# Sixteen of 98 node tiles summed from gathered rows instead of dense count matrices

### Which function is being tuned?

```python
def _lightgcn_layer(x, src, dst, num_nodes):
    msgs = x[src]
    summed = jax.ops.segment_sum(msgs, dst, num_segments=num_nodes)
    counts = jax.ops.segment_sum(jnp.ones((src.shape[0],), x.dtype), dst, num_segments=num_nodes)
    denom = jnp.maximum(counts, 1.0)
    return summed / denom[:, None]
...
for _ in range(NUM_LAYERS):          # 3
    x = _lightgcn_layer(x, src, dst, n)
x = _layernorm(x + ...)              # then the edge message pass
```

### Which lines change?

Pairs 0 to 7 (`HQ = 8`) no longer get a count matrix; 41 pairs (`DP`) stay dense. For each of the 16 tiles a span of 35 x 128 edges that covers the tile is loaded once (source and destination ids). In each layer GpSimd gathers the source rows of these edges in 40 blocks of 14 indirect DMAs (128 rows of 384 bytes each), VectorE compares the edges' destinations with 0 to 127 to make one-hots, and TensorE sums with 14 matmuls a block. One block goes with each dense pair but the last. Since rows are gathered from memory, layers one and two now also store their results (XP2, XP3), and layer three's gathers wait for all of XP3. The loops of TensorE and VectorE are unrolled by ten pairs instead of two.

```diff
+HQ = 8
+DP = PAIRS - HQ
+GC = 35
+SPAN = GC * P
+GB = 7
+PARTS = GC // GB
+BLKS = HQ * PARTS
...
-                    for j in range(g * JG, (g + 1) * JG):
+                    for j in range(g * JG if i < 2 else max(2 * HQ, g * JG), (g + 1) * JG):
...
+            for t in range(2 * HQ):
+                at_edge = sp.value_load(first_at[0:1, t:t + 1], min_val=0, max_val=E - SPAN)
+                for to, e in ((src_at, src), (span_dst.rearrange("p (t c) -> p t c", c=GC), dst)):
+                    sp.dma_start(to[:, t, :], e[bass.ds(at_edge, SPAN)].rearrange("(p c) -> p c", c=GC)).then_inc(spans_in, 16)
...
+def gather_rows(pool, XP, src_at, rows, used, fetched, before):
+
+    for b in range(BLKS):
+        k, m = b // PARTS, b % PARTS
+        if before + b >= 2:
+            pool.wait_ge(used, before + b - 1)
+        for i in range(2):
+            for d in range(GB):
+                at = m * GB + d
+                pool.indirect_dma_start(rows[:, b % 2, i * GB + d, :], None, XP.rearrange("p (j c) -> (p j) c", c=3 * C),
+                                        bass.IndirectOffsetOnAxis(ap=src_at[:, 2 * k + i, at:at + 1], axis=0))\
+                    .then_inc(fetched[b % 2], 16)
...
+                    if k == 2 and not early(h, 1):
+                        pick(dve, h.back(1), sel, values, near_at, used, sel_ready, 0)
+                    if k == 6 and h.place % PARTS == 0 and not early(h, 1):
+                        edge_finish(h)
...
+                    if s == 17:
+                        edge_sums(pe, h.back(1), sel, rows, edge_acc, sel_ready, fetched, edge_made, used, 0)
...
+def pick(dve, b, sel, values, near_at, used, sel_ready, before):
+
+    m = b.place % PARTS
+    if before or not early(b, 2):
+        dve.wait_ge(used, before + b.c - 1)
+    ids = near_at[:, bass.ds(b.fifth, 1), m * GB:(m + 1) * GB, :].rearrange("p k c i -> p (k c) i")
+    dve.tensor_tensor(sel[:, b.b2, :, :, :], values[:, 0:P, :].unsqueeze(1).broadcast_to([P, GB, P, 2]),
+                      ids.unsqueeze(2).broadcast_to([P, GB, P, 2]), ALU.is_equal).then_inc(sel_ready, 1)
+
+def edge_sums(pe, b, sel, rows, edge_acc, sel_ready, fetched, edge_made, used, layer):
+
+    m = b.place % PARTS
+    pe.wait_ge(fetched[b.b2], 16 * 2 * GB * (layer * BLKS // 2 + b.turn2 + 1))
+    pe.wait_ge(sel_ready, layer * BLKS + b.c + 1)
+    if m == 0 and not early(b, 1):
+        pe.wait_ge(edge_made, layer * HQ + b.fifth)
+    for i in range(2):
+        for d in range(GB):
+            mm = pe.matmul(edge_acc[:, i, 0:3 * C], sel[:, b.b2, d, :, i], rows[:, b.b2, i * GB + d, :],
+                           start=(m == 0 and d == 0), stop=(m == PARTS - 1 and d == GB - 1))
+    mm.then_inc(used, 1)
...
+            gather_rows(pool, XP2, src_at, rows, used, fetched, 0)
+            pool.wait_ge(tabled, 16 * (DP + 1))
+            gather_rows(pool, XP3, src_at, rows, used, fetched, BLKS)
...
                     for half in range(2):
+                        if half and not early(h, 1):
+                            edge_sums(pe, h.back(1), sel, rows, edge_acc, sel_ready, fetched, edge_made, used, layer)
```

More of the change, by code:

```diff
@@ L88 @@
 assert J % JG == 0 and CH > NB and P == 128 and J < P and T % BLK == 0 and 2 * SLOTS == P and JG % 2 == 0
+assert GC % GB == 0 and BLKS == DP - 1 and DP % 2 == 1 and BLKS % 2 == 0 and PARTS == 5
 CLEARS = 101
@@ L196, in build_program @@
             find_nodes(nc, x, src, dst, nvec, XP, FIRST, DST, SRC2, SLOT, ET, NEAR16, BASE, BASE_F, src_f, first_row, ident, ones,
-                       cnt, has, rcnt, end_idx, start_idx, beyond)
-        general = nc.values_load(beyond[0:1, 0:1], min_val=0, max_val=3 * P)
+                       cnt, has, rcnt, end_idx, start_idx, beyond, src_at, near_at)
+        general = nc.values_load(beyond[0:1, 0:1], min_val=0, max_val=4 * P)
         with nc.If(general == 0):
@@ L212, in build_program @@
             nc.all_engine_barrier()
+        held.close()
         with nc.Else():
@@ L416, in find_nodes @@
 def find_nodes(nc, x, src, dst, nvec, XP, FIRST, DST, SRC2, SLOT, ET, NEAR16, BASE, BASE_F, src_f, first_row, ident, ones,
-               cnt, has, rcnt, end_idx, start_idx, beyond):
+               cnt, has, rcnt, end_idx, start_idx, beyond, src_at, near_at):
     with semaphores(nc) as sem_, ExitStack() as ctx:
@@ L512, in _ @@
             pe.matmul(any_ps[:, 0:1], ones[:, :], big[:, :], start=True, stop=True).then_inc(told, 1)
[L513 to L516, removed]
+            for d in range(DP):
+                q = HQ + d
+                pe.wait_ge(masked, 2 * q // JG)
+                if d >= 2:
+                    pe.wait_ge(taken, d - 1)
                 for i in range(2):
-                    mm = pe.matmul(turned_ps[q % 2][:, i, :], picked[:, 2 * q:2 * q + 2, :, i].rearrange("p j s -> p (j s)"),
+                    mm = pe.matmul(turned_ps[d % 2][:, i, :], picked[:, 2 * q:2 * q + 2, :, i].rearrange("p j s -> p (j s)"),
                                    ident_bf[:, :], start=True, stop=True)
@@ L573, in _ @@
             act.wait_ge(second_tile, 2)
[L574 to L577, removed]
+            for d in range(DP):
+                act.wait_ge(turned, d + 1)
+                act.activation(turned_sb[:, d, 0, :], turned_ps[d % 2][:, 0, :], ACT.Copy)
+                act.activation(turned_sb[:, d, 1, :], turned_ps[d % 2][:, 1, :], ACT.Identity, bias=high_base[:, 0:1])\
                     .then_inc(taken, 1)
@@ L691, in _ @@
                         dve.tensor_copy(idx[2][:, js], start[:, js]).then_inc(found[2], 1)
+                        if g == 1:
+                            o.link(dve.tensor_scalar(first_at[:, :], start[0:1, 0:2 * HQ], float(E - SPAN), None, ALU.min))
+                            dve.sem_inc(spans, 1)
                         if g < 4:
@@ L696, in _ @@
             dve.sem_inc(starts, 1)
+            dve.wait_ge(spans_in, 16 * 4 * HQ)
+            ids = src_at[:, :, :].rearrange("p t c -> p (t c)")
+            o.link(dve.tensor_scalar(span_high, ids, 7, None, ALU.logical_shift_right))
+            o.link(dve.tensor_scalar(span_base, ids, float(J), None, ALU.mult))
+            o.link(dve.scalar_tensor_tensor(ids, span_high, -float(P * J - 1), span_base, ALU.mult, ALU.add))
+            o.link(dve.tensor_copy(span_base, span_dst))
+            o.link(dve.tensor_tensor(near_at[:, :, :, :].rearrange("p k c i -> p k i c"),
+                                     span_base.rearrange("p (k i c) -> p k i c", i=2, c=GC),
+                                     tile_low[:, :].rearrange("p (k i) -> p k i", i=2).unsqueeze(3).broadcast_to([P, HQ, 2, GC]), ALU.subtract))
+            o.link(dve.memset(past[:, :], 0.0))
+            o.link(dve.tensor_tensor(span_gap[:, :], start[0:1, 1:2 * HQ + 1], start[0:1, 0:2 * HQ], ALU.subtract))
+            o.link(dve.tensor_reduce(past[0:1, :], span_gap[:, :], AX, ALU.max))
+            o.link(dve.tensor_scalar(past[0:1, :], past[0:1, :], float(SPAN), None, ALU.is_gt))
             for b in range(2):
@@ L714, in _ @@
             o.link(dve.tensor_tensor(big[:, :], big[:, :], wide[:, :], ALU.add))
+            o.link(dve.tensor_tensor(big[:, :], big[:, :], past[:, :], ALU.add))
             dve.tensor_tensor(big[:, :], big[:, :], most[:, :], ALU.add).then_inc(asked, 1)
[L717 to L722, removed]
+            for g in range(2 * HQ // JG, NG):
+                js = slice(max(2 * HQ, g * JG), (g + 1) * JG)
+                n = js.stop - js.start
+                dve.wait_ge(fetched[2][g], 16 * n)
+                o.link(dve.tensor_tensor(mask[:, 0:n, :], slot_id[:, :].unsqueeze(1).broadcast_to([P, n, SLOTS]),
+                                         cnt[:, js].unsqueeze(2).broadcast_to([P, n, SLOTS]), ALU.is_lt))
+                o.link(dve.scalar_tensor_tensor(picked[:, js, :, 0], picked[:, js, :, 0], 1.0, mask[:, 0:n, :], ALU.add, ALU.mult))
                 dve.sem_inc(masked, 1)
@@ L753, in first_layer @@
         xp = sb("xp", [P, 2, 3, C], BF16)
+        rows = sb("rows", [P, 2, 2 * GB, 3 * C], BF16)
+        sel = sb("sel", [P, 2, GB, P, 2], BF16)
         count = [ctx.enter_context(nc.psum_tensor(f"one_count{s}", [P, 2, 512], F32)) for s in range(2)]
         acc = [ctx.enter_context(nc.psum_tensor(f"one_acc{i}", [P, 512], F32)) for i in range(2)]
+        edge_acc = ctx.enter_context(nc.psum_tensor("one_edge_acc", [P, 2, 512], F32))
         listed, hot_ready, counted, taken, issued, storing = (
@@ L758, in first_layer @@
         summed, made, order, values_set = (sem(n) for n in ("summed", "made", "order", "values_set"))
+        sel_ready, used, edge_made, edge_order, tabled = (sem(n) for n in ("sel_ready", "used", "edge_made", "edge_order", "tabled"))
         x_in = [sem(f"x_in{g}") for g in range(NG)]
-        brought, stored = ([sem(f"{n}{b}") for b in range(2)] for n in ("brought", "stored"))
+        brought, stored, fetched = ([sem(f"{n}{b}") for b in range(2)] for n in ("brought", "stored", "fetched"))
```

(93 more changed lines are left out.)

76 lines of the change are left out of this document (46 added, 30 removed).

### Where does the old version spend its time?

How to read it: one execution, slowest core, us unless ns; L and a number is a source line. 1 busy time by engine, 2 the same in 40 slices (tenths; PEclk the granted TensorE clock), 3 DMA queues, 4 the chain that set the end, 5 groups by cost and what they waited for, 6 DMA issues and landing times. The chain is left out here.

```text
span 11050.3 us, 221405 instructions
## 1 busy us (share of the span) xinstructions
PE 7431.9 (67%) x84069; PEld 5878.4 (53%) x84471; DVE 3390.3 (31%) x6011; ACT 3181.0 (29%) x5425; POOL 3410.4 (31%) x3551
## 2 busy tenths in 40 slices
PE   0299999999999646666666666666666666666662
PEld 0199999999999334444444444444444444444441
DVE  4488888211000622222222222222222222222225
ACT  0288888100000122222222222222222222222221
POOL 6500000000000044444444444444444444444440
PEclk9999999999999666666666666666677666666666
DMA  4222222455555233333333333333333333333334
GB/s 88 83 119 107 107 107 118 175 198 198 198 198 198 78 86 80 81 81 81 81 81 81 81 81 81 81 80 81 81 81 80 81 81 81 80 80 81 81 81 124
DMA packets 582281, 1136.98 MB, mean 103 GB/s; under 512 B 364135, under 2 KB 412967, under 8 KB 561108
## 3 DMA queue, kind: packets, MB, share of 16 engines
q1 hardware_dynamic: 413120, 666.18, 17.4%
q0 software_dynamic: 164192, 439.34, 15.5%
q10 hardware_dynamic: 4164, 20.53, 0.6%
HBM read 901.14 MB, written 224.54 MB: 102 GB/s over the span
## 5 line engine op out<-in xcount | busy, mean ns | idle before, releaser
L1474 POOL DMA_INDIRECT edge_rows<-node_table,edge_et x3224 | 3075.6, 954 | 3853.9 <-DMA edge_et<-edges_turned 2943.0
L932 PE MATMUL two_acc<-x_parts,two_win 128*128 128x192 bf16 x19208 | 1590.4, 246 | 17.1 <-DMA two_win<-adjacency 14.1
L932 PEld LDWEIGHTS two_acc<-x_parts,two_win 128*128 128x128 fp8e4 x19208 | 1589.2, 98 | 18.2 <-issue 17.5
L1529 PE MATMUL edge_seg<-edge_rows,edge_sel 128*32 128x66 f32 x6448 | 1125.4, 266 | 349.7 <-issue 347.8
L880 ACT ACTIVATE one_win<-one_count 128x784 fp8e4<-128x784 f32 x1568 | 1284.1, 824 | 176.7 <-PE one_count L843 88.6
L1525 PE MATMUL edge_seg<-edge_rows,edge_sel 128*32 128x66 f32 x6448 | 1099.6, 265 | 344.6 <-issue 343.3
L1589 ACT ACTIVATE edge_seg<-edge_seg 128x66 f32<-128x66 f32 x806 | 182.1, 226 | 3974.7 <-remote 3222.6
L1534 PE MATMUL edge_seg<-edge_seg,edge_edge_now 128*1 128x66 f32 x6448 | 703.6, 272 | 898.3 <-issue 897.5
L1666 DVE RECIPROCAL edge_ssq<-edge_ssq 128x8 f32<-128x8 f32 x403 | 81.9, 203 | 3944.2 <-ACT edge_ssq L1581 3944.2
L1526 PE MATMUL edge_seg<-edge_rows,edge_sel 128*32 128x66 f32 x6448 | 1010.1, 270 | 299.3 <-issue 299.0
L1528 PE MATMUL edge_seg<-edge_zx,edge_sel_r 128*32 128x66 f32 x6448 | 965.7, 271 | 333.5 <-issue 332.1
(11 more groups left out here) (267 smaller groups left out, 10401.8 us busy)
## 6 DMA issues: line engine op xcount, KB each, us to landing
two_win<-adjacency SPq DMA_DIRECT2D x98, 3136.0 KB, 10.2
adjacency<-one_win SPq DMA_DIRECT2D x49, 3136.0 KB, 9.1
edge_near<-near_ids SPq DMA_DIRECT2D x403, 192.0 KB
edge_rows<-node_table,edge_et POOLq DMA_INDIRECT x3224
node_sums<-edge_seg SPq DMA_DIRECT2D x806, 33.0 KB
end_sums<-node_sums SPq DMA_DIRECT2D x7, 1848.0 KB
edge_yd<-y_parts SPq DMA_DIRECT2D x806, 12.0 KB
end_own<-node_table SPq DMA_DIRECT2D x7, 1820.0 KB
```

The source lines that it names most:

```text
L932: mm = pe.matmul(acc[b][:, half * 3 * C:(half + 1) * 3 * C], win[:, b, half, j, :].bitcast(FP8), now[:, j, :], start=(j == 0), stop=(j == ...
L1474: pool.indirect_dma_start(rows[:, h.b, t, :], None, T5, bass.IndirectOffsetOnAxis(ap=et[:, h.b, 0, t:t + 1].bitcast(I32), axis=0))\
L1529: pe.matmul(into(0), sel[:, h.b, 2, t, :], row[:, X_F1:X_F1 + W6], start=False, stop=False, tile_position=(0, 0))
```

### What were the times without the change?

| | before |
|---|---|
| device time, median of 3 (lowest to highest) | 11049.72 us (11045.58 to 11055.4) |
| the profiled execution's own time | 11054.96 us |
| its span in the profile | 11050.3 us |
| mean granted TensorE clock over the span | 0.791 of full speed |
| TensorE, VectorE, ScalarE, GpSimd busy in 1000 to 1900 us (first layer) | 838.73, 770.64, 789.64, 0.00 us of 900 |
| the same in 2100 to 2900 us (later layers) | 796.97, 110.83, 0.00, 0.00 us of 800 |
| share of the DMA engines in these two stretches | 0.26 and 0.50 |

### What was predicted before the run?

Later layers were taken as bound by TensorE, the first by three nearly full engines. Savings of 165 us (first layer) and 120 us (later layers), less 10 us for ordering stored tables, make 275 us: 10,775 us, between 10,690 and 10,865.

### What happened to the run time?

New time over old: 1.0719, so slower.

The changed kernel takes 11,847.12 us (median of 8; 11,831.38 to 11,857.62) beside 11,052.31 us for the kernel before: a ratio of 1.0719, with a 95% interval of 1.0707 to 1.0730. It is 795 us slower, where 275 us less was forecast.

A forecast was written before the change was run, and what follows sets the result against it.

The forecast's parts named there:

- TensorE needs 17.4 us a pair, but GpSimd runs beside it: Later layers: 14 gathers make 17.4 us beside TensorE; with some VectorE stretching, 17.9 us a block, 731 instead of 795 us.
- 120 us were to be saved: Later layers: 40 blocks at 17.9 us plus some 15 us of start and end, about 60 us saved in each.
- The first layer was to save 165 us: First layer: 238 us of pairs fall away, 1.8 us a pair comes back; 31.6 us a pair, 1296 us.
- the 1.8 of 2.3 us a pair: First layer: 1.2 us of TensorE matmuls and 1.1 us of VectorE one-hots added a pair; 1.8 expected to show.
- The strongest way to the other side: First layer: gathers at 3.25 + 0.30 us, 50 us a block, kernel about 11,470 us; slower by over 0.2% had 0.05.
- 14 gathers fitted into a pair of the first layer, as forecast: First layer: 16 long VectorE operations and eight short ones a pair, so 14 gathers were expected to pass within it.
- The right sign: Whole kernel: slower by over 0.2%, given 0.05; faster by over 0.2% had 0.93.
- What follows the layers was put at no change: After the layers: the edge pass was said not to change.

### Why was the prediction wrong?

- The main cause of the measured 795 us: while GpSimd issues indirect gathers back to back, TensorE gets nearly no matmuls issued beyond the first four or five gathers in a row. With 14 gathers a block (what goes with one dense pair) a pair of the later layers took 31.2 us; with none 17.6, with four 17.8, with eight 23.7, and with 28 plain transfers of the same size from the same queue 17.7. With the gathers left out the whole kernel took 10,680 us, where the kernel before took 11,063 beside it; with them it took 11,847.
- The step that failed was "TensorE needs 17.4 us a pair, but GpSimd runs beside it": the two were taken as independent, so that the slower of 17.4 us of TensorE and 17.9 us of gathers would set the pair. Each figure was right (17.6 us without gathers; 14 gathers at 0.95 + 0.30 us make 17.5 us), but the overlap was wrong. End to end the two would make 35.1 us, and 31.2 were measured: 17.5 us of gathers, in which TensorE does about 90 of a pair's 210 matmuls, most of them in the first six us, and then 13.7 us of free running. In the later layers 120 us were to be saved and 961 were lost.
- A part of each pair's loss is the clock, which the prediction didn't have either. In one pair TensorE's granted clock was 1.00 as the stutter began, fell to 0.50 in it, and was still 0.51 for some 6 us behind it, in which 39 matmuls ran where 75 ran at 1.00. Runs of 95 to 98 matmuls behind the gathers took 9.4 to 10.9 us instead of 8 (83 ns each), so an estimate from these is 1.5 to 3 of the 13.6 us that the gathers cost a pair.
- The first layer was to save 165 us. It saved 100 with the gathers and 163 with them left out (1449 us before, 1348 and 1286 after). So the sum of what goes and what comes back fitted, though the 1.8 of 2.3 us a pair that were expected to come back had been chosen and not worked out, and how they came about was not measured. The missing 63 us belong to the gathers too. They cost less there, and eight gathers a block cost next to nothing (1287 us). Beside VectorE's long operations a gather takes 1.35 us instead of 0.95, so they come less close behind one another; that this is why was not tried.
- The strongest way to the other side was said to be VectorE holding up the gathers (3.25 us each, 11,470 us). It didn't happen: 14 gathers fitted into a pair of the first layer, as forecast, and the loss came from the layers in which VectorE is nearly idle. The right sign was named there for a wrong reason.
- What follows the layers was put at no change. It took 51 us less (7441 to 7390), and 59 less with the gathers left out; the kernel before with nothing but its loops lengthened took 21 less. Each of these is one profile, and the cause is open. So without gathers the 383 us saved, more than the 275 forecast, are not all the sum's doing.
- A reason that I held first also fell: that TensorE's loops, unrolled by ten pairs instead of two, had to be fetched again beside the gathers. Loops of two with the gathers took 11,838 us, with no instruction packets for TensorE's loops in the later layers; the kernel before with loops of ten took 11,062 beside 11,063 us.
- The kernel before showed the pattern, in a stage that I didn't read because the change leaves it alone. Its edge pass in the timeline, where GpSimd gathers eight times for each block of edges:

```profile
7000.82 1.04 POOL L1474 DMA_INDIRECT edge_rows<-node_table,edge_et  x1 [1.11 <-issue]
...
7007.17 0.22 PE L1529 MATMUL edge_seg<-edge_rows,edge_sel 128*32 128x66 f32 x1 [0.41 <-issue]
...
7007.89 0.23 PE L1529 MATMUL edge_seg<-edge_rows,edge_sel 128*32 128x66 f32 x1 [0.50 <-issue]
...
7008.46 0.95 POOL L1474 DMA_INDIRECT edge_rows<-node_table,edge_et  x1 [0.30 <-issue]
7008.59 0.22 PE L1534 MATMUL edge_seg<-edge_seg,edge_edge_now 128*1 128x66 f32 x1 [0.42 <-issue]
7009.31 0.29 PE L1534 MATMUL edge_seg<-edge_seg,edge_edge_now 128*1 128x66 f32 x4 [0.50 <-issue]
```

Matmuls start 0.7 us apart (7007.17, 7007.89, 7008.59, 7009.31) some 6 us behind the first gather of a run, idle for "issue". Over the whole edge pass TensorE stood idle for 897.5 us for "issue" ahead of the L1534 matmuls alone. That this is the same thing is likely by its shape; no run took the gathers out of that stage.

What stays open is how a gather reaches TensorE. It differs from the plain transfer in three ways that were not told apart: it reads its row numbers from SBUF, its rows lie scattered, and its issue takes 0.95 instead of 0.53 us. VectorE feels the gathers too, which any explanation has to fit: from 1000 to 1700 us, in the first layer, it stood idle for "issue" ahead of its narrower one-hot for 29.6 us with 14 gathers a block, 31.4 with eight and 11.7 with four, but for 0.2 to 0.9 us with no gathers or with plain transfers. Nor is it shown what the reserve is that carries TensorE through the first 5 to 8 us.

### What carries over to other kernels?

Work moved to an engine that was idle isn't free only because its own time fits: read, in a stage of the same kernel where the two already run side by side, what the other engine does meanwhile, and take idle time marked "issue" there as a possible price. For gathers by GpSimd beside dense TensorE work the price here was next to nothing for four in a row and 1.25 to 1.5 us of a pair's time for each further one, the lower clock included; where the row choice can be had by plain transfers, these cost TensorE at most 0.2 us a pair here. And before a theory on what is new in a trace is believed, each novelty is to be taken out alone: streaming code and gathers came together here, and only one mattered.

### What did the runs show of the hardware that was not expected?

- TensorE's issue slowed to one to six matmuls at a time, with starts some 0.7 us or a multiple of it apart, from 5 to 8 us behind the first of a row of gathers until about 2 us behind the last, with no semaphore to wait for that the profile shows, no instruction packets on the queue that fetches its loops (in the kernel with loops of two pairs) and the DMA engines at 14 to 19%. The page "SBUF — State Buffer" of the Trainium skill, section "SBUF: two separate sides", says of the engine side: "PE, ACT, and DVE's dedicated pair never wait on anyone". By that rule a gather of GpSimd's couldn't hold TensorE up through the ports. The plain transfers agree with it (196 matmuls in 16.33 us beside 14.8 us of issuing); what the gathers do, 31.2 instead of 17.6 us a pair, must go another way or break it, and no run shows which.
- Streaming TensorE's code cost next to nothing: with loop bodies of ten pairs instead of two the kernel before kept its time (ratio 0.9999, 0.9989 to 1.0008), though 1.13 MB of instructions instead of 0.11 were fetched in 700 us; a pair of the later layers took 16.4 instead of 16.3 us.
- One plain transfer of a whole block took GpSimd 1.08 us, 14 took 7.4 us and 14 gathers 17.5 us for the same bytes.
